# A decoder layer on one core: the second gate's product of each pair of heads put ahead of the first head's mixed values on TensorE

## The chip, the core and the metric

The kernel runs on one core of a Trainium2 chip. The metric is the device time of one execution in microseconds (us). A core has five engines with a queue each, which run side by side and wait for each other by semaphores only: TensorE (PE in the profile, its weight loads PEld), VectorE (DVE), ScalarE (ACT), GpSimd (POOL), and SyncE (SP), which here only issues DMAs.

## The reference, cut to what matters

The layer takes 16 sequences of 128 tokens with 256 channels. Its first part is an attention with 16 heads of 128 channels and no softmax; two further parts (a WKV mixing of the channels over time, then a mixture of experts) follow, each with a layer norm.

```python
qkv  = silu(x @ w_qkv.T)                    # per head: q, k, v, each 128 wide
out  = decayed_causal(q @ k.T) @ v          # per head; written here without the blocks of 32
out  = norm_w * out * rsqrt(mean(out * out) + 1e-6)     # over all heads
y    = (sigmoid(x @ w_gate.T) * out) @ w_out.T
x1   = layernorm(x + y)
x2   = layernorm(x1 + wkv(x1, ctx))         # a recurrence over the 128 tokens
x3   = layernorm(x2 + moe(x2))
```

## The kernel before, in words

The attention runs over four groups of four sequences (512 tokens each; the loop variable `g`), and in each group over eight pairs of heads (`hp`, counted 0 to 7 below; `it` = 8g + hp). Everything that TensorE computes for one head of a group fills one bank of PSUM, 128 x 512.

Products with weights are made of three products of fp32r numbers each (leading part and remainder of both sides, without the product of the two remainders), over two halves of the channels: six matmuls of 512 columns for a projection (`project`, line 856). The products of the attention itself are full fp32: `scores` (880), `mixes` (890), and the transposes `turn` (917). A full fp32 product of 128 x 128 x 128 shows in the trace as two matmuls with a weight load each.

For one pair, TensorE's function `pair` writes its work in this order: the values of two sequences, `scores` of head 0, gate of head 0 ("g0"), `outs` of head 1 of the pair before, values of the other two sequences, query and key of head 1 ("qk1", two projections), `mixes` of head 0, gate of head 1 ("g1"), `scores` of head 1, query and key of the next pair's head 0, `mixes` of head 1, and `outs` of head 0 (903), which adds to `y_ps`. Projections go to two banks in turn, `proj_ps0` and `proj_ps1`. One of these may be written again when ScalarE's tanh has read it (`tanh`, 1150) and VectorE has scaled it out (`scaled`, 1374), or, for a gate, when ScalarE has read it. So the projection "qk1" with j = 0 goes to bank 1, the one with j = 1 to bank 0, and "g1" to bank 1.

After `mixes` of a head, ScalarE squares the result (`squares`, 1156), VectorE gates it (`gate`, two instructions of line 1392, which write `gated_full` and the leading part `gated`), GpSimd adds the square to `sq_sum` (725) and makes the remainder of `gated` (728). `outs` waits for this remainder. After `scores`, VectorE multiplies with the decays (`mask`, 1379), and `mixes` of the same head waits for that. VectorE's order in a pair is `gate` of head 0, then `mask` of head 1.

In groups 1 to 3, the second and third part's work on the group before is strewn among the pairs: each pair has four places where each engine's `mixing(place)` puts its share, by the table `PLACE` (pair 1, for example, has the places 4 to 7). `key0` (place 5) and `x2T0` (place 25) are transposes of TensorE into the bank `turn_ps`, which ScalarE copies to `key` (1167 and 1187); `key1` and `x2T1` (places 6 and 26) use the same bank, and on TensorE they wait for the first copy. `exp_args` is at place 9, `new_kept` at 13, the scan `den` at 14, `quot0` at 17, all on VectorE. `mixing(1)` is the second place of each pair. In group 0 ScalarE and GpSimd split the weights of the next pair there instead. Group 3 also has ScalarE's first copies of expert weights (`lead_w1`, line 1195) in pairs 1, 4, 6 and 7, ahead of its `mixing(1)`. The shared and the eight routed experts come after the attention.

## Time and profile before

| | before |
|---|---|
| device time, median of 3 runs | 1014.7 us (1013.66 to 1015.82) |
| the profiled execution's own time | 1013.36 us |
| its span, first to last instruction | 1011.5 us |
| TensorE busy | 950.8 us, 94% |
| VectorE busy | 668.3 us, 66% |
| GpSimd busy | 489.1 us, 48% |
| ScalarE busy | 475.7 us, 47% |
| mean granted TensorE clock | 0.986 |

The busy share of an engine is an average over the whole execution. The attention takes the first 607 us, with 32 pairs; a pair of group 0 is 17.56 us long. Times of rows count from the first instruction of the span. In a row that starts a group of matmuls, the time is that at which the first of them starts, and the duration runs to the modelled end of the last one, so that the durations of two groups in a row overlap; what a group costs TensorE is the distance from its start to the next group's start.

### The profile page before, as it was taken

How to read it: one execution, taken by the hardware profiler on the slowest of the kernel's cores; microseconds unless marked ns; L12 is line 12 of the kernel's file. 1: busy time of each engine (PE TensorE's matmuls, PEld its weight loads, DVE VectorE, ACT ScalarE, POOL GpSimd, SP SyncE). 2: the span in 40 equal slices, each digit the busy share in tenths (PEclk: the TensorE clock that was granted, in tenths of full speed). 3: DMA queues.
4: the chain of work that ended last, by engine and by line, in shares of the span. 5: the costliest groups of instructions: out<-in, count | busy, mean ns of one | idle time of the engine just before them, and what ended most of it. 6: DMA issues, size and time to landing. Idle time of an engine off the chain costs nothing.

```text
span 1011.5 us, 18559 instructions
## 1 busy us (share of the span) xinstructions
PE 950.8 (94%) x6528; PEld 883.4 (87%) x6528; DVE 668.3 (66%) x1206; ACT 475.7 (47%) x885; POOL 489.1 (48%) x412
## 2 busy tenths in 40 slices
PE   5799999999999999999999999989999999999970
PEld 4699999988999888999988997779999999999960
DVE  3855554688755679756789758885656665566554
ACT  3454543343333343343343345736666665666523
POOL 5776663444423455423555335602536554465463
PEclk9999999999999999999999999999999999999995
DMA  7747666666346355357364443710432423333054
GB/s 237 242 157 249 218 238 228 217 196 229 126 147 207 125 174 172 125 178 257 122 199 141 132 167 125 245 53 20 140 109 97 141 88 122 116 99 112 19 183 168
DMA packets 90509, 159.66 MB, mean 158 GB/s; under 512 B 9246, under 2 KB 41282, under 8 KB 90434
## 3 DMA queue, kind: packets, MB, share of 16 engines
q1 hardware_dynamic: 83842, 138.58, 42.0%
q0 software_dynamic: 6592, 20.08, 5.7%
q8 instruction: 48, 0.79, 0.3%
q14 instruction: 27, 0.22, 0.1%
HBM read 113.91 MB, written 45.76 MB: 158 GB/s over the span
## 4 chain that ended last, share of the span: by engine, by line
PE 78%; DVE 10%; POOL 4%; issue 3%; DMA 2%; ACT 1%; SPq 1%; DVEq 0%; POOLq 0%; ACTq 0%
PE proj_ps L856 22%; PE y_ps L1064 12%; PE val_ps L868 8%; PE y_ps L903 7%; PE proj_ps L1057 7%; PE mixed_ps L890 5%; PE score_ps L880 4%; PE mixed_ps L1057 4%; PE score_ps L1057 4%; PE val_ps L1064 2%; PE turn_ps L917 2%; POOL gated L728 1%; DVE den L1467 1%; POOL slot_rows L680 1%; DVE gated L1392 1%
## 5 line engine op out<-in xcount | busy, mean ns | idle before, releaser
L856 PE MATMUL proj_ps<-x,w_both 128*128 128x512 f32 x1152 | 294.9, 400 | 10.7 <-DVE x L1589 8.9
L856 PEld LDWEIGHTS proj_ps<-x,w_both 128*128 128x128 f32 x1152 | 208.5, 190 | 49.0 <-DVE x L1589 8.9
L725 POOL TENSOR_TENSOR sq_sum<-sq_sum,square 128x512 f32<-128x512 f32 x64 | 83.5, 1305 | 262.5 <-ACT square L1156 262.1
L1706 DVE TENSOR_TENSOR hid<-full,hid 128x320 fp32r<-128x320 f32 (+1 forms) x160 | 110.3, 702 | 97.5 <-ACT hid L1322 96.7
L1064 PE MATMUL y_ps<-w_p,hid 128*128 128x256 f32 x1152 | 151.7, 283 | 4.6 <-DVE hid L1706 4.6
L1064 PEld LDWEIGHTS y_ps<-w_p,hid 128*128 128x128 f32 x1152 | 146.3, 191 | 8.3 <-issue 6.0
L706 POOL TENSOR_TENSOR w_p<-w_stage,w_p 128x512 fp32r<-128x512 f32 x72 | 97.6, 1366 | 105.4 <-ACT w_p L1195 64.4
L1150 ACT ACTIVATE tanh_qk<-proj_ps 128x512 f32<-128x512 f32 x128 | 76.4, 597 | 113.5 <-PE proj_ps L856 113.5
L903 PE MATMUL y_ps<-wo_both,gated 128*128 128x256 f32 (+1 forms) x768 | 106.5, 288 | 3.9 <-POOL gated L728 3.8
L903 PEld LDWEIGHTS y_ps<-wo_both,gated 128*128 128x128 f32 x768 | 97.8, 190 | 10.6 <-POOL gated L728 6.1
L868 PE MATMUL val_ps<-w_both,x 128*128 128x256 f32 x768 | 103.7, 284 | 3.0 <-DVE v_sb L1374 2.9
L1150 ACT ACTIVATE tanh_v<-val_ps 128x512 f32<-128x512 f32 x64 | 38.3, 598 | 137.2 <-PE val_ps L868 137.2
L868 PEld LDWEIGHTS val_ps<-w_both,x 128*128 128x128 f32 x768 | 96.6, 191 | 4.1 <-DVE v_sb L1374 4.0
L728 POOL TENSOR_TENSOR gated<-gated_full,gated 128x512 fp32r<-128x512 f32 x64 | 94.1, 1471 | 11.3 <-DVE gated L1392 8.3
L1057 PE MATMUL proj_ps<-feed,w_p 128*128 128x320 f32 (+1 forms) x480 | 87.2, 328 | 0.0
L1374 DVE SCALAR_TENSOR_TENSOR v_sb<-tanh_v,val_ps 128x512 f32<-128x512 f32 x64 | 43.8, 684 | 62.7 <-ACT tanh_v L1150 61.9
L1057 PEld LDWEIGHTS proj_ps<-feed,w_p 128*128 128x128 f32 x480 | 73.9, 188 | 3.0
L890 PEld LDWEIGHTS mixed_ps<-masked,v_sb 128*128 128x128 f32 x512 | 66.5, 191 | 9.2 <-issue 2.5
L1374 DVE SCALAR_TENSOR_TENSOR q_sb<-tanh_qk,proj_ps 128x512 f32<-128x512 f32 x64 | 43.8, 684 | 42.9 <-ACT tanh_qk L1150 41.9
L890 PE MATMUL mixed_ps<-masked,v_sb 128*128 128x128 f32 x512 | 67.8, 275 | 2.8 <-issue 2.1
L1150 ACT ACTIVATE tanh_g<-proj_ps 128x512 f32<-128x512 f32 x64 | 38.3, 598 | 67.0 <-PE proj_ps L856 67.0
L880 PE MATMUL score_ps<-q_sb,k_sb 128*128 128x128 f32 x512 | 67.5, 275 | 0.0
(250 smaller groups left out, 1519.4 us busy)
## 6 DMA issues: line engine op xcount, KB each, us to landing
w_both<-w_parts SPq DMA_DIRECT2D x72, 512.0 KB, 4.5
w_stage<-in_w SPq DMA_DIRECT2D x36, 512.0 KB, 4.2
w_parts<-w_both SPq DMA_DIRECT2D x24, 512.0 KB, 4.6
w_both<-w_parts SPq DMA_DIRECT2D x48, 256.0 KB, 3.3
wo_both<-wo_parts SPq DMA_DIRECT2D x24, 512.0 KB, 5.3
w_stage<-in_wp SPq DMA_DIRECT2D x24, 256.0 KB, 4.7
slot_rows<-init_row POOLq DMA_DIRECT2D x8, 650.0 KB, 5.1
rows_in<-slot_rows SPq DMA_DIRECT2D x8, 650.0 KB, 4.1
```

The lines of the kernel that those rows point to most:

```text
L706: g_.tensor_tensor(out=parts_[1], in0=whole, in1=parts_[0].bitcast(F32), op=ALU.subtract).then_inc(s[done], 1)
L728: g_.tensor_tensor(out=gated[r][1][:], in0=gated_full[:], in1=gated[r][0][:].bitcast(F32), op=ALU.subtract)\
L856: m = nc.tensor.matmul(proj_ps[bank][:], w_slot[i][:, a:a + HD], x_parts[g][k][:, c, :], start=(n == 0), stop=(n == len(products) - 1))
L868: m = nc.tensor.matmul(val_ps[:, b, :], x_parts[g][k][:, c, t:t + T], w_slot[i][:, a:a + 2 * HD], start=(n == 0), stop=(n == len(products) ...
L880: m = nc.tensor.matmul(score_ps[:, t], k_sb[r][:, t], q_sb[r][:, t], start=True, stop=True)
L890: m = nc.tensor.matmul(mixed_ps[:, t], v_sb[:, b, r * HD:(r + 1) * HD], masked[r][:, t], start=True, stop=True)
L903: m = nc.tensor.matmul(y_ps[:, b, :], gated[r][i][:, b * T:(b + 1) * T], w, start=False, stop=(last and i == 1), skip_group_check=True)
L1057: m = nc.tensor.matmul(to, lhs, feed[at % 2][k][:, c, cols], start=(j == 0), stop=(j == len(products) - 1))
L1064: m = nc.tensor.matmul(accs[j], hid[n % RING][i][:, j * P:(j + 1) * P], w2_p[k][:, f * C:(f + 1) * C], start=False, stop=(f == FC - 1 and ...
L1150: nc.scalar.activation(to, of, ACT.Tanh, scale=0.5).then_inc(s[done], 1)
L1374: v.scalar_tensor_tensor(out=to, in0=r, scalar=1.0, in1=ps, op0=ALU.add, op1=ALU.mult).then_inc(s[done], 1)
L1706: v.tensor_tensor(rest, full[k % 4][:, 0:cols.stop - cols.start], lead.bitcast(F32), ALU.subtract) .then_inc(s["hid_rest"], 1)
```

## The change

In TensorE's `pair`, `project(..., "g1", ...)` and `mixing(1)` now stand ahead of `mixes(it, 0)`, so that `mixes` of head 0 and `scores` of head 1 stand side by side. ScalarE's tanh of the second gate moves ahead of `squares(it, 0)`, and so ahead of what follows it there (the weights' leading parts, `mixing(1)`). VectorE's `mixing(1)` moves ahead of `gate(it, 0)`. The scan `num` gets a wait for its own end, since its successors now stand nearer; the count of such waits goes from 31 to 32. GpSimd's and SyncE's programs are the same as before.

```diff
                 weights("qk1", it, loaded)
                 project(1, 3 * it + 1, "qk1", g, 0)
                 project(0, 3 * it + 2, "qk1", g, 1)
-                mixes(it, 0)
-                mixing(1)
                 weights("g1", it, loaded)
                 project(1, 3 * it + 2, "g1", g)
+                mixing(1)
+                mixes(it, 0)
                 scores(it, 1)
...
                 tanh(3 * it + 3, "proj0", tanh_qk[0][:], proj_ps[0][:])
+                tanh(3 * it + 3, "proj1", tanh_g[1][:], proj_ps[1][:], "proj1_free")
                 squares(it, 0)
...
                 mixing(1)
-                tanh(3 * it + 3, "proj1", tanh_g[1][:], proj_ps[1][:], "proj1_free")
...
                 if "num" in now:
-                    v.tensor_tensor_scan(num[:, 1:], keep_e[:], diff[:], 0.0, ALU.mult, ALU.add)
+                    link(v.tensor_tensor_scan(num[:, 1:], keep_e[:], diff[:], 0.0, ALU.mult, ALU.add))
...
+                mixing(1)
                 gate(it, 0)
-                mixing(1)
                 mask(it, hp, 1)
...
-            GROUP_LINKS = 31
+            GROUP_LINKS = 32
```

TensorE in pair 1 of a group with mixing, as a difference (- before, + now). A row is one line's instructions on end, with their count; `turn_ps<-ident,x` is the transpose of place 5, and the second one is that of place 6.

```order
 L868 MATMUL val_ps<-w_both,x 128x256 x12
-L856 MATMUL proj_ps<-x,w_both 128x512 x12
-L890 MATMUL mixed_ps<-masked,v_sb 128x128 x4
+L856 MATMUL proj_ps<-x,w_both 128x512 x18
 L917 MATMUL turn_ps<-ident,x 128x128 x4
-L856 MATMUL proj_ps<-x,w_both 128x512 x6
+L890 MATMUL mixed_ps<-masked,v_sb 128x128 x4
 L880 MATMUL score_ps<-q_sb,k_sb 128x128 x4
 L917 MATMUL turn_ps<-ident,x 128x128 x4
```

The third projection follows the two others at once, the first transpose follows it, and `mixed_ps` comes behind both, next to the scores. In pairs without a transpose the same happens without the two L917 rows.

ScalarE in the same pair: `tanh_g` is the tanh of the second gate, and `key<-turn_ps` the copies of the two transposes.

```order
 L1150 ACTIVATE tanh_qk<-proj_ps 128x512
+L1150 ACTIVATE tanh_g<-proj_ps 128x512
 L1156 ACTIVATE square<-mixed_ps 128x512
 L1162 ISA
 L1165 ISA
 L1167 COPY key<-turn_ps 128x512
-L1150 ACTIVATE tanh_g<-proj_ps 128x512
 L1162 REGISTER_ALU
 L1167 COPY key<-turn_ps 128x512
```

The tanh moved from between the two copies to ahead of the square; the first copy still stands behind the square.

VectorE in pair 3, where `diff<-new_d,ctx_sb` is the step `new_kept` of place 13 and `den` the scan of place 14.

```order
 L1374 SCALAR_TENSOR_TENSOR k_sb<-tanh_qk,proj_ps 128x512
-L1392 SCALAR_TENSOR_TENSOR gated_full<-tanh_g,mixed_ps 128x512
-L1392 SCALAR_TENSOR_TENSOR gated<-tanh_g,mixed_ps 128x512
 L1477 TENSOR_TENSOR diff<-new_d,ctx_sb 128x1024
+L1392 SCALAR_TENSOR_TENSOR gated_full<-tanh_g,mixed_ps 128x512
+L1392 SCALAR_TENSOR_TENSOR gated<-tanh_g,mixed_ps 128x512
 L1379 SCALAR_TENSOR_TENSOR masked<-score_ps,decay 128x512
 L1467 SCALAR_TENSOR_TENSOR den<-keep_e,new_e 128x1024
```

The two gating instructions now follow the mixing step and stand right ahead of the mask.

## Rows read from the trace of the kernel before

**Rows 1.** The page, part 1: busy time, share of the span, instructions.

```profile
PE 950.8 (94%) x6528; PEld 883.4 (87%) x6528; DVE 668.3 (66%) x1206; ACT 475.7 (47%) x885; POOL 489.1 (48%) x412
```

**Rows 2.** Timeline, one pair of group 0: start, duration, engine, instruction, what it waited for.

```profile
99.41 2.90 PE L856 MATMUL proj_ps<-x,w_both 128*128 128x512 f32 x12
101.62 0.69 DVE L1374 SCALAR_TENSOR_TENSOR q_sb<-tanh_qk,proj_ps 128x512 f32<-128x512 f32 x1 [0.69 <-ACT tanh_qk L1150]
101.93 1.08 PEld L890 LDWEIGHTS mixed_ps<-masked,v_sb 128*128 128x128 f32 x8
102.15 1.05 PE L890 MATMUL mixed_ps<-masked,v_sb 128*128 128x128 f32 x8
...
105.23 2.98 PE L856 MATMUL proj_ps<-x,w_both 128*128 128x512 f32 x12
108.05 1.05 PE L890 MATMUL mixed_ps<-masked,v_sb 128*128 128x128 f32 x8
108.85 1.68 PE L903 MATMUL y_ps<-wo_both,gated 128*128 x12
```

**Rows 3.** Timeline, group 1 pair 2: a wait of TensorE for the mask.

```profile
213.42 2.98 PE L856 MATMUL proj_ps<-x,w_both 128*128 128x512 f32 x12
...
215.76 0.68 DVE L1379 SCALAR_TENSOR_TENSOR masked<-score_ps,decay 128x512 f32<-128x512 f32 x1
...
217.41 1.68 PE L903 MATMUL y_ps<-wo_both,gated 128*128 128x256 f32 x12
```

**Rows 4.** Timeline, group 1 pair 1: the two transposes and the first copy.

```profile
191.28 1.05 PE L890 MATMUL mixed_ps<-masked,v_sb 128*128 128x128 f32 x8
...
192.17 0.60 PE L917 MATMUL turn_ps<-ident,x 128*128 128x128 f32 x4
192.37 0.60 ACT L1156 ACTIVATE square<-mixed_ps 128x512 f32<-128x512 f32 x1 [0.29 <-PE mixed_ps L890]
...
192.94 0.59 ACT L1167 COPY key<-turn_ps 128x512 f32<-128x512 f32 x1
...
194.89 0.60 PE L917 MATMUL turn_ps<-ident,x 128*128 128x128 f32 x4
```

**Rows 5.** Timeline, group 3 pair 1: first copy and second transpose.

```profile
491.08 0.59 ACT L1167 COPY key<-turn_ps 128x512 f32<-128x512 f32 x1
...
492.60 0.60 PE L917 MATMUL turn_ps<-ident,x 128*128 128x128 f32 x4
```

**Rows 6.** Timeline, group 1 pair 3: gate, remainder, scan, `outs`.

```profile
230.97 0.68 DVE L1392 SCALAR_TENSOR_TENSOR gated<-tanh_g,mixed_ps 128x512 fp32r<-128x512 f32 x1
...
231.83 2.15 POOL L728 TENSOR_TENSOR gated<-gated_full,gated 128x512 fp32r<-128x512 f32 x1
...
233.54 2.58 DVE L1467 TENSOR_TENSOR_SCAN den<-keep_e,new_e 128x1024 f32<-128x1024 f32 x1
...
241.06 1.70 PE L903 MATMUL y_ps<-wo_both,gated 128*128 128x256 f32 x12 [0.48 <-POOL gated L728]
```

**Rows 7.** Timeline, group 3 pair 7, the last pair.

```profile
603.30 0.68 DVE L1392 SCALAR_TENSOR_TENSOR gated<-tanh_g,mixed_ps 128x512 fp32r<-128x512 f32 x1
...
604.33 0.69 DVE L1379 SCALAR_TENSOR_TENSOR masked<-score_ps,decay 128x512 f32<-128x512 f32 x1 [0.35 <-PE score_ps L880]
...
605.07 1.16 PE L890 MATMUL mixed_ps<-masked,v_sb 128*128 128x128 f32 x8 [0.45 <-DVE masked L1379]
```

**Rows 8.** Timeline, the first two pairs of group 0: TensorE's waits.

```profile
24.23 1.13 PE L890 MATMUL mixed_ps<-masked,v_sb 128*128 128x128 f32 x8 [2.07 <-issue]
...
30.82 1.66 PE L856 MATMUL proj_ps<-x,w_both 128*128 128x512 f32 x6 [1.80 <-ACT tanh_g L1150]
...
45.20 1.69 PE L868 MATMUL val_ps<-w_both,x 128*128 128x256 f32 x12 [2.68 <-DVE v_sb L1374]
```

**Rows 9.** Timeline, group 0: GpSimd's remainder of head 1 and its `outs`.

```profile
111.39 1.28 POOL L728 TENSOR_TENSOR gated<-gated_full,gated 128x512 fp32r<-128x512 f32 x1
...
114.09 1.60 PE L903 MATMUL y_ps<-wo_both,gated 128*128 x12
```

**Rows 10.** Timeline past the attention: a long wait of TensorE.

```profile
627.00 0.85 PE L917 MATMUL turn_ps<-ident,x 128*128 128x128 f32 x4 [2.53 <-DVE x L1408]
```

**Rows 11.** Windows: stretch, length, busy per engine, granted clock, DMA share, GB/s.

```profile
627.00:631.00 4.00, 4.00 (x15) 3.47 (x16) 2.69 (x3) 1.17 (x2) 3.32 (x3) 0.57 0.29 102
```

## The prediction, made before the changed kernel ran

> **What bounds the kernel now.** I read three views in this order. The page's busy shares come first: TensorE is busy for 94% of the span [rows 1], no other engine for more than two thirds. So nothing that leaves TensorE's work as it is can gain much, and what makes TensorE wait costs its full length. Next comes the timeline of one pair of group 0. TensorE's groups follow each other without a gap there, and the reader is to see what each costs from its start to the next start: twelve projection matmuls 2.74 us (99.41 to 102.15), so a projection of six 1.37, and a block of eight full fp32 matmuls 0.80 (108.05 to 108.85) [rows 2]. Last come the timelines of the pairs with mixing, to see which handover ends close to TensorE's next start. There is little slack in several places, and the change moves work across exactly these.
>
> **The merging of the fp32 blocks.** The diff removes one change from fp32r to fp32 and back in each of 32 pairs. After an fp32 block twelve projection matmuls take 2.82 us (105.23 to 108.05), after another kind 2.74 [rows 2]. That looks like 0.08 for a change of kind. But where a block of fp32 is followed by more of it, it takes 0.89 (191.28 to 192.17) and not 0.80 [rows 4]: the 0.08 belong to the block's last matmul, and are only booked on the follower. Two blocks apart cost 2 x (0.80 + 0.08) = 1.76, two together 0.89 + 0.80 + 0.08 = 1.77. So the gain is nothing. Bounds: 0 and, if the 0.08 did go away, 32 x 0.08 = 2.6 us. I take 0, as the transposes are the same kind of work in the very place.
>
> **The bank of the second gate.** This is the large term. "g1" goes to bank 1, which the first half of "qk1" fills; before, `mixes` stood between the last two uses and covered the emptying. VectorE scales bank 1 out at 101.62 + 0.69 = 102.31, while TensorE would begin with the weights of the next group at 101.93 and its matmuls at 102.15 [rows 2]. "g1" now stands there and must wait. What such a wait costs is shown by a pair in which the mask is late: it ends at 215.76 + 0.68 = 216.44. A load begins 0.22 ahead of its matmuls (102.15 - 101.93), and these 2.82 after the projections' start, so the load was due at 213.42 + 2.82 - 0.22 = 216.02, and VectorE ends 0.42 behind that. The stretch to the next group took 217.41 - 213.42 = 3.99 where 108.85 - 105.23 = 3.62 is the undisturbed one: 0.37 lost [rows 2, 3]. So a wait costs the lateness less 0.05. For "g1" the lateness is 102.31 - 101.93 = 0.38, the cost 0.33 per pair. The chain that sets it (TensorE's last matmul, tanh, scaling) starts with TensorE's own work and holds in all pairs, so it is 31 x 0.33 = 10.2 us, with the first pair costed below. Bounds: by the matmuls' start alone 102.31 - 102.15 = 0.16 a pair, 5.0 us; with the lateness in full and 0.05 for the handover, 0.43, 13.3 us. I take 10.
>
> **The turned copies.** In pairs 1 and 6 of groups 1 to 3, the second transpose waits for ScalarE's copy of the first, which stands behind the square, which waits for `mixes`. `mixes` moves back by a projection and, in these pairs, a transpose of four matmuls (0.11 each by 0.89 / 8 [rows 4]): 1.37 + 0.45 = 1.82. Square and copy move with it, as the square begins 1.09 after `mixes` (191.28 to 192.37) and the copy right behind it. The second transpose keeps its place. The copy ends at 192.94 + 0.59 = 193.53, 1.36 ahead of the transpose at 194.89 [rows 4]; a handover takes 0.05 (mask end 604.33 + 0.69 = 605.02 to `mixes` 605.07 [rows 7]). The wait is 1.82 + 0.05 - 1.36 = 0.51. Pair 6 repeats this within 0.1, and group 2 like group 1: 4 x 0.5 = 2.0. In group 3 a weight copy stands between square and copy, which ends at 491.67, 0.93 ahead of 492.60 [rows 5]: 0.94 each, twice, 1.9. Together 3.9 us; bounds 3 and 5.
>
> **Pair 3 and the scan.** The remainder on GpSimd takes 1.28 undisturbed [rows 9], but 2.15 when VectorE's fp32 product with two SBUF inputs has begun before it [rows 6], and the scan `den`, due at 233.54, takes until 236.12, which is 2.14 after that remainder's end at 233.98 [rows 6]. So of these two the later one waits. VectorE's order is turned, and its total up to the mask stays; the gates end where the product did, at 230.97 + 0.68 + 1.37 = 233.02, and the remainder, 0.18 later (231.65 to 231.83 [rows 6]), runs from 233.2 to 234.5. The scan starts its 2.14 then and ends 0.5 later than before. All behind it on VectorE, the second gate and through its remainder `outs`, already waited for at 241.06 [rows 6], moves by 0.5. Three groups: 1.6 us; bounds 0 and 3. In pair 2 the mask becomes punctual and the 0.37 of [rows 3] goes, but the following instructions on VectorE are held by the remainder in the same way, and `outs` at the pair's end stays put: no gain taken, at most 1.1 in three groups.
>
> **The ends.** In the last pair no projection stands between `scores` and `mixes` of head 1. The mask starts at 604.33; now it comes behind the gates, which end at 603.30 + 0.68 + 1.37 = 605.35, so `mixes` starts 0.05 after 605.35 + 0.69 instead of at 605.07 [rows 7]: about 0.9 us later, and what follows hangs on it; bounds 0 and 1.1. In the first pair the wait of 1.80 for the tanh goes away, but TensorE's later wait for VectorE of 2.68 [rows 8] takes it up, and ScalarE's chain of splits and decays, which feeds VectorE there, starts later by up to 1.9 (1.37 plus the bank's wait) less the tanh of 0.6 moved ahead of it and an idle time for a DMA: I take +0.6, bounds -1.8 and +1.9.
>
> **What is hidden.** In group 0 GpSimd's chain of splits moves back by 1.37. The remainder of head 1 ends at 112.67, and `outs` starts its matmuls at 114.09 [rows 9]: 1.42 of cover against 1.37 plus 0.05. I take nothing; the bound is 0.2 in each of seven pairs, 1.4. In group 3 pair 1 GpSimd's and VectorE's instructions meet in a new order, which may cost one remainder (1.28 [rows 9]); I take 0.5. The wait after the scan `num` costs at most a handover in three pairs, 0.15: nothing. GpSimd's and SyncE's queues issue the same DMAs in the same order; the weights' stores and loads of group 0 move together.
>
> **Sum.** 10.2 + 3.9 + 1.6 + 0.9 + 0.6 + 0.5 = 17.7 us. On the profiled execution's own 1013.4 this gives 1031.1; the median of the runs stands 1.3 above that execution, so I say 1032 us.
>
> **The clock, a rule weighed.** TensorE was granted 0.57 of full speed for 4 us, that is mostly 1.2 GHz, right behind its wait of 2.53 [rows 10, 11]; this costs (1 - 0.57) x 4.00 = 1.7 us once. The new waits are each under 1 us except behind the first pair, where one of 2.68 grows by up to 0.6 [rows 8]. I take no fall, as no wait of under a microsecond adds up to such a pause.
> The Trainium skill, "TensorE: Matmul & The Clock Gate", section "What's actually happening", says that the throttled state is the default and activity releases it, which speaks against any change that spreads pauses; rows 10 and 11 agree with it. By that rule one fall behind the first pair, as priced above, would make 1034, which is in the range.
>
> **The rivals.**
> The forecast (chance 0.62): all terms near their values, 1028 to 1035.
>
> The bank's wait does not come about, because emptying is quicker when "g1" is what TensorE waits with, or costs its lower bound (0.12): 17.7 less 5 to 10 gives 1022 to 1027. For it: the matmuls' start is only 0.16 late. Against it: the load is 0.38 late, and [rows 3] shows that the load is what counts.
>
> The handovers between GpSimd and VectorE also fall badly, with 1.4 in group 0, the scan's upper bound and a fall of the clock (0.12): 17.7 + 1.4 + 1.4 + 1.7 gives up to 1037.
>
> No measurable change (0.03): the diff merges nothing that matters and all the waits hide in slack. Against it: TensorE has no slack in [rows 2].
>
> Faster (0.02): a change of kind costs TensorE something that the start times don't show, in each of the 32 pairs. It decides from (17.7 + 2.0) / 32 = 0.62 us for a pair; at 0.7 the time would be 1010. Against it: the rows leave no more than 0.08.
>
> Anything else, slower (0.09).
>
> **How the numbers follow.** 1032 is the time of the likeliest case. Its own bounds and the lower part of the second rival make the range 1025 to 1037, which leaves out about 2 in 10. A measurement of this kernel can tell 0.2%, 2.0 us, from no change. Slower by more: 0.62 + 0.12 + 0.12 + 0.09 = 0.95; the same 0.03; faster 0.02.
>
> **What would show it.** In the profile after, TensorE waits for VectorE's `q_sb` ahead of a projection in nearly every pair, each some 0.3 to 0.4 us as lost time, and a pair of group 0 is 17.9 long instead of 17.56. In pairs 1 and 6 of groups 1 to 3 the second transpose waits for ScalarE's `key`, by 0.5 and in group 3 by 0.9. `mixes` and `scores` together take 1.7 us from start to next start. In pair 3 the scan ends 0.5 later against TensorE, and `outs` of head 1 waits longer for GpSimd. In the last pair `mixes` waits 0.9 more for the mask. I would be wrong if the pair of group 0 kept 17.56 us, or if the fp32 blocks together took clearly less than 1.7.

## The result and the profile after

| | before | after |
|---|---|---|
| time, median of 4 runs | 1014.18 us (1013.56 to 1015.82) | 1036.33 us (1035.08 to 1037.54) |
| the profiled execution's own time | 1013.4 us | 1037.2 us |
| its span | 1011.5 us | 1035.2 us |
| mean granted clock | 0.986 | 0.983 |

The ratio is 1.0214, 95% interval 1.0197 to 1.0231: the change makes the kernel 2.1% slower. The forecast was 1032.0 with a range of 1025 to 1037, so the sign and the range held and the value was 4.3 us low. Between the two profiled executions the kernel grew by 23.8 us where the sum of the forecast was 17.7. The miss of the sum is therefore 6.1 us. That the medians show only 4.3 is luck: the forecast added 0.9 because the median before stood above the profiled execution, and after the change it stands 0.9 below it.

The page of the changed kernel, part 1, answers to [rows 1]:

```profile
PE 962.8 (93%) x6524; PEld 884.0 (85%) x6528; DVE 666.9 (64%) x1206; ACT 476.1 (46%) x885; POOL 481.4 (47%) x412
```

TensorE shows 12.0 us more busy time for the same matmuls. That is not more work. About 3.2 us of it lie in the first two pairs (up to 58.64 us, against 55.37 before), where the clock was lower for two stretches. Most of the rest is waiting: a projection's matmuls start 0.23 us apart, but each record is 0.39 long, so that of a pause of 0.37 only 0.14 shows as idle time. Such waits must be found from start times, as in the timeline of one pair of group 0 after, which answers to [rows 2]:

```profile
103.67 4.66 PE L856 MATMUL proj_ps<-x,w_both 128*128 128x512 f32 x18
...
105.88 0.69 DVE L1374 SCALAR_TENSOR_TENSOR q_sb<-tanh_qk,proj_ps 128x512 f32<-128x512 f32 x1 [0.70 <-ACT tanh_qk L1150]
...
106.69 1.21 PEld L856 LDWEIGHTS proj_ps<-x,w_both 128*128 128x128 f32 x6 [0.54 <-issue]
...
108.16 1.05 PE L890 MATMUL mixed_ps<-masked,v_sb 128*128 128x128 f32 x8
109.05 1.06 PE L880 MATMUL score_ps<-q_sb,k_sb 128*128 128x128 f32 x8
109.86 2.98 PE L856 MATMUL proj_ps<-x,w_both 128*128 128x512 f32 x12
112.68 1.05 PE L890 MATMUL mixed_ps<-masked,v_sb 128*128 128x128 f32 x8
```

Three things are to be seen. The eighteen projection matmuls take 108.16 - 103.67 = 4.49 us; twelve and six apart are 2.74 + 1.37 = 4.11 [rows 2]. The load for "g1" begins at 106.69, behind the scaling of bank 1, which ends at 105.88 + 0.69 = 106.57. And `mixes` with `scores` takes 109.86 - 108.16 = 1.70, the twelve projections behind them 2.82 as before: nothing is gained. The whole pair, from `mixes` of head 1 to the next, is 18.03 us long (112.68 to 130.71); it was 17.56.

TensorE's chain of waits after, in total us, number, longest, holds the other new places:

```profile
PE val_ps L868 <- DVE v_sb L1374: 3.9, 2, 3.6
PE proj_ps L856 <- DVE q_sb L1374: 2.7, 1, 2.7
...
PE mixed_ps L890 <- DVE masked L1379: 1.4, 1, 1.4
PE turn_ps L917 <- ACT key L1187: 1.3, 3, 0.8
PE turn_ps L917 <- ACT key L1167: 1.3, 3, 0.8
PE score_ps L880 <- DVE q_sb L1374: 1.2, 1, 1.2
```

All of these are new or larger than before. The bank wait of every pair is not among them, though it is the largest term; only the first pair's, of 2.7, is. The same view of the weight loads (PEld) has the others: loads of line 856 wait 32 times, 19.7 us together, under the name "issue". In the kernel before, this row does not appear.

Measured between the starts of `mixes` of head 1 in one pair and in the next, the profiled executions differ as follows.

| where the 23.7 us of the span are | predicted | measured |
|---|---|---|
| bank wait, 31 pairs | 10.2 | 31 x 0.37 = 11.5 |
| merging of the fp32 blocks | 0 | 0 |
| second transpose, six pairs | 3.9 | 4.1 |
| pairs 1 to 4 of groups 1 to 3, besides | 1.6 + 0.5 | 2.9 |
| group 0, GpSimd's edge | 0 | 0.45 |
| first pair | 0.6 | 1.3 |
| TensorE's clock behind it, in the second pair | 0 | 1.6 |
| last pair, up to the turned values at 649.65, besides the bank | 0.9 | 0.85 |
| all behind it (not traced to a cause) | 0 | 1.0 |

### The profile page after: what moved, and what is told of

Its sections match the earlier page's. It is cut to its first block, busy times and chain, and to the rows that moved or that the text cites. A ratio compares the mean times of both kernels' runs of the same rounds, so it can differ in the third digit from the quotient of the medians.

```text
span 1035.2 us, 18561 instructions
## 1 busy us (share of the span) xinstructions
PE 962.8 (93%) x6524; PEld 884.0 (85%) x6528; DVE 666.9 (64%) x1206; ACT 476.1 (46%) x885; POOL 481.4 (47%) x412
## 4 chain that ended last, share of the span: by engine, by line
PE 74%; DVE 13%; ACT 4%; POOL 4%; issue 3%; DMA 1%; DVEq 0%; SPq 0%; POOLq 0%; ACTq 0%
PE proj_ps L856 19%; PE y_ps L1064 12%; PE val_ps L868 7%; PE y_ps L903 7%; PE proj_ps L1057 7%; PE mixed_ps L890 5%; PE score_ps L1057 4%; PE mixed_ps L1057 4%; PE score_ps L880 3%; DVE q_sb L1374 2%; PE val_ps L1064 2%; ACT tanh_qk L1150 2%; PE turn_ps L917 2%; POOL gated L728 2%; DVE den L1467 1%
## 5 line engine op out<-in xcount | busy, mean ns | idle before, releaser
L856 PEld LDWEIGHTS proj_ps<-x,w_both 128*128 128x128 f32 x1152 | 209.0, 190 | 66.7 <-issue 19.7
L728 POOL TENSOR_TENSOR gated<-gated_full,gated 128x512 fp32r<-128x512 f32 x64 | 89.8, 1403 | 16.2 <-DVE gated L1392 14.1
L1392 DVE SCALAR_TENSOR_TENSOR gated_full<-tanh_g,mixed_ps 128x512 f32<-128x512 f32 x64 | 43.9, 685 | 60.7 <-ACT square L1156 59.9
```

The lines of the kernel that those rows point to most:

```text
L728: g_.tensor_tensor(out=gated[r][1][:], in0=gated_full[:], in1=gated[r][0][:].bitcast(F32), op=ALU.subtract)\
L856: m = nc.tensor.matmul(proj_ps[bank][:], w_slot[i][:, a:a + HD], x_parts[g][k][:, c, :], start=(n == 0), stop=(n == len(products) - 1))
```

## Experiments on the bank and the fp32 blocks

**values_between.** On the changed kernel, the second half of the values stands between the two halves of "qk1", so that 1.44 us of other work cover the emptying of bank 1.

```diff
-                values(it, g, 1)
                 weights("qk1", it, loaded)
                 project(1, 3 * it + 1, "qk1", g, 0)
+                values(it, g, 1)
                 project(0, 3 * it + 2, "qk1", g, 1)
```

ScalarE's tanh and VectorE's scaling of the second half of the values move behind those of the first `qk1` bank.

> The changed kernel (1036.3 us) with the values of the second two sequences put between the two halves of qk1 on TensorE, and the tanh and scaling of the two swapped on ScalarE and VectorE to match, so that bank 1 has a values block more to be emptied in before the second gate's projection. Theory (the bank's wait costs 0.37 us in each pair): the wait for q_sb ahead of g1 goes away in all pairs, a pair of group 0 falls from 18.02 to about 17.65 us, and the kernel takes 1036.3 - 31 x 0.37 = 1025 us. Rival (eighteen projection matmuls in a row are slower in themselves, or the pair's extra time is GpSimd's lateness): the extra time stays, 1034 to 1037 us.

Measured: 1019.32 us (1019.01 to 1021.11), 1.0055 of the kernel before (1.0036 to 1.0075), 17 us less than the changed kernel. The timeline of a pair of group 0:

```profile
102.36 1.05 PE L890 MATMUL mixed_ps<-masked,v_sb 128*128 128x128 f32 x8
103.25 1.06 PE L880 MATMUL score_ps<-q_sb,k_sb 128*128 128x128 f32 x8
104.07 2.98 PE L856 MATMUL proj_ps<-x,w_both 128*128 128x512 f32 x12
...
112.93 1.68 PE L903 MATMUL y_ps<-wo_both,gated 128*128 x12
114.45 1.55 PE L856 MATMUL proj_ps<-x,w_both 128*128 128x512 f32 x6
...
117.27 2.91 PE L856 MATMUL proj_ps<-x,w_both 128*128 128x512 f32 x12
120.02 1.05 PE L890 MATMUL mixed_ps<-masked,v_sb 128*128 128x128 f32 x8
```

The stretch from the last projections to `mixes` is 2.75 again (117.27 to 120.02). The fp32 blocks stand together and still take 104.07 - 102.36 = 1.71. The pair is 17.65 long, and the 0.09 over 17.56 lie in `outs` of head 1, 1.52 instead of 1.44. The row with the 32 waits of weight loads is down to 2, of 3.2 us together. So the bank's wait is what made these pairs longer, and the merging gives nothing even where nothing stands against it. Only 11.5 of the 17 us are the bank. In the two profiles the second pair ends 4.8 us earlier (53.85 against 58.64 at its `mixes` of head 1), because this order shortens the first pairs too: the wait at 45 us is 1.7 instead of 3.6, and the clock stays full until 989 us.

**split_scores.** On the kernel before, `scores` of head 0 is cut in two by three projection matmuls, so each pair has one more fp32 block than before.

```diff
-                scores(it, 0)
+                scores(it, 0, (0, 1))
...
-                project(0, 3 * it + 1, "g0", g)
+                project(0, 3 * it + 1, "g0", g, 0, lambda: scores(it, 0, (2, 3)))
```

> The kernel of before with scores of head 0 cut in two halves in each pair, the second half put in the middle of the projection g0: one change from fp32 to fp32r and back more in each of 32 pairs, nothing else. Theory (a change of kind costs nothing, what a start-to-start reading shows after an fp32 block belongs to that block): the same as before within 0.3 us, and a pair of group 0 keeps 17.56 us. Rival (each change costs the 0.08 us that the reading shows): 17.64 us a pair and 2.6 us in all, 1016.8 us.

Measured: 1016.12 us (1013.32 to 1016.97), 1.0007 (0.9996 to 1.0019). The timeline:

```profile
113.34 0.61 PE L882 MATMUL score_ps<-q_sb,k_sb 128*128 128x128 f32 x4
113.70 0.94 PE L858 MATMUL proj_ps<-x,w_both 128*128 128x512 f32 x3
114.48 0.61 PE L882 MATMUL score_ps<-q_sb,k_sb 128*128 128x128 f32 x4
114.84 0.94 PE L858 MATMUL proj_ps<-x,w_both 128*128 128x512 f32 x3
115.62 1.59 PE L906 MATMUL y_ps<-wo_both,gated 128*128 x12
```

From 113.34 to 115.62 are 2.28 us, and undivided the same matmuls took 0.81 + 1.47 = 2.28; the pair keeps 17.56. Four fp32 matmuls read 0.36 and the three projections behind them 0.78, that is 0.08 moved from the one to the other, and nothing paid for two more changes of kind. The twelve executions fall into two groups, five from 1013.3 to 1014.6 and seven from 1016.1 to 1017.0, so the median by itself looks like the rival's 1016.8; the interval of the ratio (up to 1.9 us) leaves out the rival's 2.6, and the unchanged pair decides. The rival "faster" is gone.

## Experiments on the order of ScalarE and VectorE

**copy_first.** On the changed kernel, ScalarE's copies stand ahead of the square of head 0 in groups 1 to 3.

```diff
+                if copies_first:
+                    mixing(1)
                 squares(it, 0)
...
-                mixing(1)
+                if not copies_first:
+                    mixing(1)
```

> The changed kernel with ScalarE's mixing(1) put ahead of squares(it, 0) in groups 1 to 3, so that the copy of the first transpose no longer stands behind the square. Theory (the second transpose waits because the copy stands behind the square): the waits for key in pairs 1 and 6 go away, 4 x 0.5 + 2 x 1.0 = 4.0 us, giving 1032.3 us; a little less if the later square delays the gates. Rival (the transposes wait for each other by the shared bank whatever ScalarE does): no change, 1036 us.

Measured: 1033.2 us (1032.97 to 1034.25), 1.0189 (1.017 to 1.0209): 3.1 less. All six waits of the second transpose are gone from its trace (pairs of 19.26 instead of 19.77, and of 19.29 instead of 20.26), which is 4.0 us. In group 3 one pair grew by 0.98 (19.99 against 19.01). Its timeline across engines shows why:

```profile
515.61 2.28 DVE L1441 TENSOR_TENSOR_SCAN top<-step_w,key 128x1024 f32<-128x1024 f32 x1
515.87 3.08 POOL L728 TENSOR_TENSOR gated<-gated_full,gated 128x512 fp32r<-128x512 f32 x1 [1.41 <-DVE gated L1395]
...
519.00 1.22 PE L903 MATMUL y_ps<-wo_both,gated 128*128 128x256 f32 x8 [1.77 <-POOL gated L728]
```

GpSimd's remainder, 1.3 us by itself, begins inside VectorE's scan and takes 3.08; it ends 1.06 behind the scan. `outs` waits 1.77 for it.

**both.** The edits of values_between and copy_first together.

> The changed kernel with two edits at once: the second half of the values stands between the two halves of "qk1", and in groups 1 to 3 ScalarE's copies of the turned activations stand ahead of the squares. Theory (the loss is the bank wait of 0.37 in each pair plus the transposes' waits for ScalarE's copies, and the two are independent): the kernel with the values between measured 1019.3, its transposes still lose 4.1, and the copies alone gave 3.1 of that back, so 1016.2 us, between 1015.2 and 1017. Rival (the two edits get in each other's way, since ScalarE's copy comes between other instructions once the values have moved): 1018 to 1020.

Measured: 1016.42 us (1015.65 to 1019.1), 1.0030 (1.0019 to 1.0040). The two effects add up as expected. With fp32 together and neither the bank's nor the copies' wait left, the kernel is still 0.3% slower than before.

**gates_first.** On the changed kernel, VectorE keeps its order of before: gates of head 0, then mixing.

```diff
-                mixing(1)
                 gate(it, 0)
+                mixing(1)
                 mask(it, hp, 1)
```

The wait behind the scan `num` goes away with it.

> The changed kernel, with VectorE's part of the change undone: the gates of head 0 stand ahead of its mixing work again, and the wait behind the scan num is gone. TensorE's and ScalarE's orders stay changed. Theory A (the extra 2.9 us in pairs 2 to 4 of groups 1 to 3 come from VectorE's turned order, which makes its copies and fp32 products meet GpSimd's instructions): 1033.4 us. Theory B (they come from the later mixed values, so that gates and GpSimd's remainder are late in any order): with the gates first VectorE's other work waits for the late square, so 1036.3 or more, up to 1039.

Measured: 1047.34 us (1046.64 to 1049.48), 1.0325 (1.0309 to 1.0341), 11 us more than the changed kernel. Its chain of waits, and the timeline of pair 2 of group 1:

```profile
PE mixed_ps L890 <- DVE masked L1379: 11.7, 12, 2.0
```

```profile
224.00 0.69 DVE L1392 SCALAR_TENSOR_TENSOR gated_full<-tanh_g,mixed_ps 128x512 f32<-128x512 f32 x1 [2.12 <-ACT square L1156]
...
225.21 0.73 DVE L1448 TENSOR_SCALAR new_e<-keep_e 128x1024 f32<-128x1024 f32 x1
225.97 1.66 DVE L1449 TENSOR_SCALAR keep_e<-keep_e 128x1024 f32<-128x1024 f32 x1
227.55 0.68 DVE L1379 SCALAR_TENSOR_TENSOR masked<-score_ps,decay 128x512 f32<-128x512 f32 x1
```

VectorE stands idle for 2.12 us until the late square comes, and the mixing step then pushes the mask. Theory A fell clearly, and B's figure was too small. Once `mixes` is late, the turned order of VectorE is needed: it fills that idle time.

**vector_only.** The kernel before, with VectorE's part of the change alone (`mixing(1)` ahead of `gate(it, 0)`, and the wait behind `num`).

> The kernel of before with VectorE's part of the change alone: its mixing work stands ahead of the gates of head 0, and waits once more behind the scan num. TensorE and ScalarE keep the order of before. Theory A (the extra 2.9 us in pairs 2 to 4 of groups 1 to 3 come from VectorE's turned order by itself): 1016 to 1017.5 us, with the loss in those pairs. Theory B (they need the mixed values to come late as well; with these early, VectorE's work up to the mask keeps its total and the gates have slack): 1014.2, within 0.8 of the kernel before.

Measured: 1016.74 us (1016.32 to 1017.52), 1.0027 (1.0017 to 1.0038). Growth of the stretch from one `mixes` of head 1 to the next over the kernel before, with the bank's 0.37 taken off for the changed kernel:

| stretch | changed kernel, groups 1, 2, 3 | vector_only, groups 1, 2, 3 |
|---|---|---|
| pair 1 to 2 | -0.25, -0.24, +0.23 | -0.26, -0.26, -0.24 |
| pair 2 to 3 | +1.48, +0.07, -0.06 | +1.85, +0.52, +0.52 |
| pair 3 to 4 | +0.59, +0.64, +0.44 | +0.12, +0.13, -0.05 |
| sum | +2.9 | +2.3 |

So 2.3 us arise from VectorE's order by itself, with `mixes` early and no bank wait. The profiled execution lost another 1.85 in the first two pairs: VectorE's turned order brings TensorE to its wait for `v_sb` earlier, the wait grows from 2.68 to 3.66, and the clock falls behind it. The values start 0.6 earlier than in the kernel before (44.61 against 45.20), and `mixes` of head 1 stands 1.85 later (57.22 against 55.37). Theory A holds for 2.3 of the 2.9 us, and B, which expected next to nothing, fell. What the late `mixes` adds is little in the sum; it moves cost from pair 2 to pair 3.

Where the 1.48 comes from is seen in group 1 pair 2 of the changed kernel, across engines:

```profile
222.63 1.29 POOL L728 TENSOR_TENSOR gated<-gated_full,gated 128x512 fp32r<-128x512 f32 x1
222.97 2.00 DVE L1453 TENSOR_SCALAR top<-diff,mixu_sb 128x512 f32<-128x512 f32 x2
...
225.78 1.29 POOL L725 TENSOR_TENSOR sq_sum<-sq_sum,square 128x512 f32<-128x512 f32 x1 [1.03 <-ACT square L1156]
225.88 1.74 DVE L1459 TENSOR_SCALAR top<-top 128x1024 f32<-128x1024 f32 x1
227.54 0.67 DVE L1374 SCALAR_TENSOR_TENSOR q_sb<-tanh_qk,proj_ps 128x512 f32<-128x512 f32 x1
...
228.91 1.13 PE L880 MATMUL score_ps<-q_sb,k_sb 128*128 128x128 f32 x8 [1.19 <-DVE q_sb L1374]
```

Two rows of VectorE that took 0.87 and 0.70 before (216.36 and 218.13 there) now take 2.00 and 1.74. Each begins 0.34 or 0.10 behind an instruction of GpSimd and ends about 1 us behind its own undisturbed length. With that, `q_sb` of the next pair is late and `scores` waits 1.19. In vector_only the same two rows take 1.99 and 1.67, and `scores` waits 1.57, so this meeting comes from VectorE's order and not from the late `mixes`. This isn't the scan of [rows 6], on which the term was built; it is the same meeting of the two engines one pair earlier.

## Experiments on the ends and on GpSimd

**first_pair_old.** The changed kernel, with the order of before in the very first pair.

```diff
+                if old_order:
+                    mixes(it, 0)
+                    mixing(1)
                 weights("g1", it, loaded)
                 project(1, 3 * it + 2, "g1", g)
-                mixing(1)
-                mixes(it, 0)
+                if not old_order:
+                    mixing(1)
+                    mixes(it, 0)
```

ScalarE's tanh and VectorE's gates follow in that pair.

> The changed kernel with the order of before, on all three engines, in the very first pair of group 0 alone. Theory (the new order of the first pair makes a wait of TensorE of 2.7 us, behind which the clock falls twice in the first 60 us): the first two pairs are 3.3 us shorter again and the clock holds, 1033.0 us. Rival (the two falls of the clock come by chance of the run, or from the second pair): 1035 to 1037 us, and the falls stay.

Measured: 1033.6 us (1032.86 to 1036.41), 1.0189 (1.0169 to 1.0208), 2.7 less.

```profile
44.86 2.93 PE L874 MATMUL val_ps<-w_both,x 128*128 128x256 f32 x12 [3.66 <-DVE v_sb L1389]
```

The values of the second pair start at 44.86; in the changed kernel at 46.52, in the kernel before at 45.20 [rows 8]. So the order of the first pair is worth 1.3 to 1.7 us. The wait in front of it is still 3.66, and the clock still falls in this execution. But the profiled execution, 1036.41 us with a mean clock of 0.981, is the slowest of the four; the three others took 1032.9 to 1034.3 us with 0.986. At 0.986 there is room for at most one stretch of 3.4 us at half the clock besides the one at the end of the kernel that every trace has, where the profiled execution has three such lengths. So in those three the theory's 1033.0 was met, and whether the clock held at 45 us in them is not shown.

**last_pair_old.** The same in the very last pair.

```diff
-OLD_ORDER = (0,)
+OLD_ORDER = (31,)
```

> The changed kernel with the order of before in the very last pair alone. Theory (there the mask of head 1 comes 0.9 later because it stands behind the gates, and the rest of the extra length at the end, up to 2.3 in all, hangs on it): 1034.0 to 1035.4 us, against 1036.3. Rival (the last pair's loss is swallowed by what follows, or its bank wait was the price in any order): no difference from the changed kernel, 1036.3. This kernel keeps no more than that pair's instructions in another order.

Measured: 1035.23 us (1033.74 to 1036.76), 1.0203 (1.0187 to 1.0218), 1.1 less by the ratios, whose intervals overlap, so the times alone don't show it. Its timeline:

```profile
627.83 1.16 PE L896 MATMUL mixed_ps<-masked,v_sb 128*128 128x128 f32 x8 [0.45 <-DVE masked L1394]
...
634.38 1.66 PE L909 MATMUL y_ps<-wo_both,gated 128*128 128x256 f32 x12
...
649.78 0.45 PE L923 MATMUL turn_ps<-ident,x 128*128 128x128 f32 x1 [2.54 <-DVE x L1423]
```

The same three places in the changed kernel:

```profile
627.82 1.16 PE L890 MATMUL mixed_ps<-masked,v_sb 128*128 128x128 f32 x8 [1.38 <-DVE masked L1379]
...
634.93 1.69 PE L903 MATMUL y_ps<-wo_both,gated 128*128 128x256 f32 x12 [0.41 <-POOL gated L728]
...
649.65 0.52 PE L917 MATMUL turn_ps<-ident,x 128*128 128x128 f32 x3 [1.83 <-DVE x L1408]
```

The profiled execution of last_pair_old had lost 1.0 us more in its first two pairs, so the absolute times can't be set against each other; the waits and the distances can. In the changed kernel the mask's wait grows by 0.93, as forecast, and a second wait of 0.4 for GpSimd follows it (627.82 to 634.93 is 7.11, against 6.55). But a later one for VectorE shrinks from 2.54 to 1.83. What an earlier wait costs is partly paid back by the next one on another chain.

**first_pair_new.** The kernel before, with only its first pair in the order of values_between (the edits of that kernel under `if new_order`, which holds in the first pair).

> The kernel of before, except in the very first pair, which has the changed order (second gate ahead of head 0's mixed values) and the second half of the values between the two halves of "qk1". In the kernel with the values between in all pairs the third pair began 1.4 us earlier than in the kernel before (71.50 against 72.92). Theory (the waits at the start belong to the first pair alone, so its order can be chosen by itself, and the gain is kept to the end): 1014.2 - 1.4 = 1012.8 us, ratio 0.9986. Rival (the gain is used up by the loading of the weights or by GpSimd's splits, which set the pace of group 0's first pairs): within 0.3 of the kernel before. Second rival (the order of the first pair brings a fall of TensorE's clock, as in the changed kernel): 1016 or more.

Measured: 1016.26 us (1015.7 to 1018.73), 1.0025 (1.0013 to 1.0036). The theory fell. In its trace `mixes` of head 1 waits 2.00 for the mask, which stands behind an fp32 product of 2.19 on VectorE:

```profile
29.71 2.19 DVE L1613 TENSOR_TENSOR x<-keep_e,x 128x1024 fp32r<-128x1024 f32 x1
...
31.83 0.68 DVE L1399 SCALAR_TENSOR_TENSOR masked<-score_ps,decay 128x512 f32<-128x512 f32 x1
...
32.56 1.16 PE L896 MATMUL mixed_ps<-masked,v_sb 128*128 128x128 f32 x8 [2.00 <-DVE masked L1399]
```

In values_between this product, which splits the tokens of a later group in VectorE's mixing place of the first pair, stands ahead of the gates and takes 1.22. This kernel had left that line of VectorE as before. The second rival's time, 1016 or more, was met too: the granted clock is 0.50 from 33.62 to 37.03 us, behind this wait of 2.00, and again from 47.27 to 50.68, behind one of 2.68.

**first_pair_whole.** The same, with that line moved too.

```diff
+                if new_order:
+                    mixing(1)
                 gate(it, 0)
-                mixing(1)
+                if not new_order:
+                    mixing(1)
                 mask(it, hp, 1)
```

> The kernel before, with the whole first pair in the order of values_between: as first_pair_new, and in that pair VectorE's mixing place (there the splitting of group 1's tokens) stands ahead of the gates of head 0 as well. In first_pair_new it stood behind them, its fp32 product took 2.19 beside GpSimd's remainder instead of 1.22, and the mask came 2 us late. Theory (that line was what first_pair_new lacked): the mask is in time, the third pair begins near 71.5 as in values_between, and the kernel takes 1012.0 to 1012.8 us, ratio 0.9985. Rival A (the second pair's wait for VectorE, 2.7 in first_pair_new and 1.7 in values_between, only shrinks where the second pair has the new order too; TensorE's clock then falls behind it): 1014 to 1016. Rival B (the first pair's order has no part in it, the starts merely scatter): 1016, as first_pair_new.

Measured: 1016.31 us (1014.61 to 1017.46), 1.0023 (1.0014 to 1.0032). Up to `mixes` of head 1 of the first pair it is as in values_between (30.05 against 30.15, before 32.32), and the mask is in time. Then

```profile
44.89 1.85 PE L874 MATMUL val_ps<-w_both,x 128*128 128x256 f32 x12 [3.65 <-DVE v_sb L1394]
```

TensorE waits 3.65 in the second pair, the granted clock is 0.66 from 45 to 50 us, and the second pair's `mixes` of head 1 stands at 56.64, against 55.37 before and 53.85 in values_between. The time alone fits rival B as well; the trace is that of rival A: the 2 us gained in the first pair only lengthen the next wait, whose end VectorE sets, and the long wait costs the clock. In values_between, where the second pair has the new order too, this wait is 1.67; no run has the new order in these two pairs alone, so whether that would keep the gain is not shown.

**both_swap and swap_alone.** GpSimd's remainder of the gated values ahead of its sum of squares, in all pairs but the last, on the kernel `both` and on the kernel before.

```diff
-                    add_square()
                     split_gated()
+                    add_square()
```

> The kernel of both edits (values between the halves of "qk1", ScalarE's copies ahead of the squares), and on GpSimd the remainder of the gated values ahead of the sum of squares, in all pairs but the last. Theory (the 0.08 in each pair of group 0 and part of the loss in pairs 2 and 3 are TensorE's waits for that remainder, which comes 1.3 sooner): 1016.4 - 0.6 - 0.8 = 1015.0 us, between 1013.5 and 1016. Rival (the remainder then waits for the gates instead, and GpSimd's sum of squares lands on VectorE's mask and products; what is saved at one end is lost at the other): 1016.4 or more.

> The kernel of before with only GpSimd's order turned: the remainder of the gated values ahead of the sum of squares, in all pairs but the last. Its trace shows 3.8 us of TensorE waiting for that remainder, in 7 places, 1.9 of it in the second pair. Theory (the remainder starts when the gates end instead of behind a sum of 1.3, and half of those waits goes): 1012.3 us, ratio 0.998. Rival (the remainder follows the gates at once in most pairs already, so that it can't start earlier, and the sum of squares only moves behind it): within 0.5 of the kernel before.

Measured: both_swap 1031.7 us (1030.54 to 1032.32), 1.0173 (1.0158 to 1.0188); swap_alone 1016.71 us (1015.82 to 1019.97), 1.0034 (1.0020 to 1.0047). Both theories fell. In both_swap each pair of group 0 is 18.77 long instead of 17.66, and TensorE waits for the split weights:

```profile
134.22 1.69 PE L872 MATMUL val_ps<-w_both,x 128*128 128x256 f32 x12 [0.94 <-POOL w_both L622]
```

The remainder now waits for the gates first, while the sum that used to fill this time comes behind it, and the splits behind both. In swap_alone, where `mixes` is early, group 0 keeps its 17.56 and the loss is in the first pairs and in pairs 2 and 3 of groups 1 to 3. None of the twelve kernels beat the kernel before; only split_scores can't be told from it.

## Why the prediction was right, and where it was not

**The merging of the fp32 blocks: right.** Predicted 0. The two blocks together take 1.70 from start to start, and the 0.08 of the last matmul is again booked on the follower, which takes 2.82. Together that is the 1.77 of the forecast, within 0.01. values_between and split_scores show it from both sides: one change of kind fewer or one more leaves a pair at 17.56 (with 0.09 in values_between that lie elsewhere).

**The bank of the second gate: right in mechanism and place, the size 10% low.** The load was due at 106.19 (twelve steps of the eighteen, 103.67 + 2.74 - 0.22) and bank 1 was free at 106.57, so it was late by 0.38, just as worked out. The step that was mis-sized is "a wait costs the lateness less 0.05". It cost 0.37 in every pair, and not 0.33: the handover took 0.12 (106.57 to 106.69), so the load began 0.50 late, and only 0.13 of that was made up. 31 x 0.04 = 1.2 us of the miss. values_between takes the wait away.

**The turned copies: right.** Six waits, 0.50, 0.51, 0.50, 0.52, 1.00 and 1.04 us, together 4.1 against 3.9; copy_first removes all but 0.05 of them.

**Pair 3 and the scan: right; pair 2: the step "no gain taken" failed.** The scan took 3.10 us and ended 2.15 behind the remainder's end, where the forecast had 2.14:

```profile
242.43 1.29 POOL L728 TENSOR_TENSOR gated<-gated_full,gated 128x512 fp32r<-128x512 f32 x1 [0.16 <-DVE gated L1392]
...
242.77 3.10 DVE L1467 TENSOR_TENSOR_SCAN den<-keep_e,new_e 128x1024 f32<-128x1024 f32 x1
```

Counted from `mixes` of head 1 in pair 3, the scan ends 0.59, 0.61 and 0.41 us later than before in groups 1, 2 and 3, and the stretches from there to the next pair's grew by 0.59, 0.64 and 0.44, 1.7 in all against 1.6. In vector_only the scan's end moves by 0.13, 0.13 and -0.05 and the stretches by 0.12, 0.13 and -0.05. No run takes the scan away by itself, but the two move together in both kernels.

For pair 2 the prediction had taken no gain and no loss. The punctual mask did give 0.25 in groups 1 and 2, and 0.24 in group 3 of vector_only. Behind it group 1 lost 1.48 net, where two rows of VectorE met GpSimd's. In group 3 pair 1 the growth of 0.23 is what is left after that gain, so nearly 0.5 was lost there, against the 0.5 of the forecast. All together it was 2.9 for 2.1.

**Group 0's edge: the step "I take nothing" failed.** The cover was 1.42 against 1.42, and I set the tie to nothing. The remainder ends at 117.20 + 1.29 = 118.49, the load of `outs` is due at 118.73 - 0.22 = 118.51, so the remainder is 0.03 late with a handover of 0.05, and 0.10 with the 0.12 seen above. The load itself begins at 118.69, 0.20 behind the remainder's end. Five pairs paid 0.08 to 0.10. In the last pair of group 0, where GpSimd has no splits ahead, the growth is 0.37 only. That these are GpSimd's is read from the times; both_swap, which should have shown it, brought a larger wait.

**The first pair: mis-sized, and a wait missed.** Its chain was +1.3 (46.52 against 45.20), where I had +0.6 within -1.8 and +1.9. first_pair_old agrees with 1.3 to 1.7, which holds whatever the clock's first fall costs. The bank's wait of the first pair is not the 0.38 of the others. It is 2.75:

```profile
24.86 1.63 PE L856 MATMUL proj_ps<-x,w_both 128*128 128x512 f32 x6 [2.75 <-DVE q_sb L1374]
```

The prediction counted no new wait above 1 us.

**The clock: the step "I take no fall" failed.** Two stretches of the changed kernel (start and end, length, busy per engine, granted clock, DMA share, GB/s):

```profile
26.36:29.77 3.41, 3.41 (x18) 3.41 (x17) 1.72 (x3) 2.14 (x5) 0.67 (x1) 0.50 1.05 380
46.84:50.25 3.41, 3.41 (x15) 3.15 (x14) 1.21 (x3) 0.60 (x1) 0.00 (x0) 0.50 0.92 296
```

Granted 0.50 is 1.2 of 2.4 GHz. It came behind waits of 2.75 and 3.65 us. Each fall takes (1 - 0.50) x 3.41 = 1.7 us of work. The second is the 1.6 of the table. The first is probably hidden, since TensorE waits 1.66 and 3.65 us after it, but no run takes it away by itself. The prediction priced one fall right and dismissed it by "The new waits are each under 1 us except behind the first pair, where one of 2.68 grows by up to 0.6". Both halves missed: the wait of 2.75 is new, and the one of 2.68 grew by 0.97.

The prediction also cited the Trainium skill ("TensorE: Matmul & The Clock Gate", section "What's actually happening": throttled by default, released by activity) and worked out one fall by it. The trace after agrees at both places: 0.50 of the clock shortly behind the wait (1.50 us behind its end and 0.32), and the full clock again while TensorE went on without a pause.

**The last pair: right** (0.85 for 0.9), though by 0.93 + 0.55 - 0.7 over three waits and not by the one.

The rivals: the bank's wait did come about. "The handovers also fall badly" was closest: it had group 0's edge, more loss in pairs 2 and 3 and one fall of the clock, up to 1037. Sorted by the cases, the result lies in that rival and not in the forecast's own 1028 to 1035.

## What to carry to other kernels

Where TensorE has no slack, price a moved block by the latest point at which each engine must have let go of its buffers: the projection moved here reused a bank 0.38 us too early, and 0.38 us in 31 pairs outweighs everything hoped of the order. Before costing a benefit, look in the trace for the thing that is to be saved; a longer start-to-start time behind a block can be the tail of that block's last instruction, which stays when the neighbour is changed. Engines' orders must be moved together: VectorE's part alone cost 3 us, leaving it out cost 11. And a tie between two chains is not nothing: the one at group 0's edge cost 0.08 to 0.10 us in five pairs.

## What the hardware showed that was not expected

The second pair's wait for VectorE, which ends between 44.6 and 49.3 us, and TensorE's clock behind it, across the traces:

| kernel | wait | granted clock behind it |
|---|---|---|
| values_between | 1.67 | 1.00 (42 to 52 us) |
| both | 1.67 | 1.00 (42 to 52) |
| swap_alone | 2.52 | 1.00 (42 to 52) |
| before | 2.68 | 1.00 (42 to 52) |
| split_scores | 2.62 | 0.50 (46.62 to 50.03) |
| first_pair_new | 2.68 | 0.50 (47.27 to 50.68) |
| gates_first | 2.68 | 0.50 (49.13 to 52.54) |
| after | 3.65 | 0.50 (46.84 to 50.25) |
| copy_first | 3.65 | 0.50 (46.60 to 50.01) |
| first_pair_whole | 3.65 | 0.50 (46.28 to 49.69) |
| first_pair_old | 3.66 | 0.50 (43.37 to 50.19) |
| last_pair_old | 3.66 | 0.50 (48.78 to 52.19) |
| vector_only | 3.66 | 0.50 (43.15 to 49.98) |

(In both_swap this wait is 0.41; a wait of 2.02 for the split weights, which ends at 43.54, is followed by 0.50 from 44.13 to 47.54.) All six waits of 3.65 or more were followed by the lower clock, waits of 2.5 to 2.7 in three traces of five. At 627 us the kernel before had a fall behind 2.53, and the changed kernel has one at 698.8 behind 1.80 (0.57 in 698.50 to 702.50), where the same wait of 1.80 in the kernel before, at 676.27, has none behind it. So waits of the same length were followed by the full clock in one kernel and by 1.2 GHz in another, and two profiles can differ by 1.7 us for one such fall alone.

In first_pair_old and vector_only the fall began inside the wait and lasted twice as long as in the others. A row of first_pair_old:

```profile
43.40:50.20 6.80, 5.34 (x19) 4.76 (x20) 3.18 (x8) 0.60 (x1) 0.46 (x1) 0.50 0.85 266
```

The other surprise is how much VectorE and GpSimd hold each other when their instructions overlap by a few tenths of a microsecond: a remainder of 1.3 takes 3.08 inside a scan of 2.28, a VectorE instruction of 0.70 takes 1.74 behind a GpSimd one of 1.29. Where such a meeting was new, it cost TensorE 0.98 us (copy_first, group 3) and 1.48 (the changed kernel, group 1).
